# A shifted tensor-engine schedule in the first attention, and a two-layer loop written out

**Profiler page.** The page is one execution under the profiler, slowest core; times in us unless marked ns, Lnnn a source line. Parts: engine busy times, 40 slices in busy tenths (PEclk is TensorE's granted clock), DMA queues, the critical chain, the costliest instruction groups (busy, mean ns, idle before and its releaser), DMA issues. The chain is left out here.

```text
span 2283.7 us, 79402 instructions
## 1 busy us (share of the span) xinstructions
PE 2120.1 (93%) x28692; PEld 1624.4 (71%) x28692; DVE 1602.4 (70%) x3862; ACT 1190.1 (52%) x2449; POOL 941.3 (41%) x1551
## 2 busy tenths in 40 slices
PE   7899999999967999999999979869999999999799
PEld 4555555555535777777777769857777777777698
DVE  4777777777735777777777758657777777777586
ACT  2666666666643444444444448634444444444486
POOL 2555555555534333333333215433333333333155
PEclk6999999999957999999999989979999999999899
DMA  4000000000001111011111101111111111111011
GB/s 147 2 1 0 0 0 0 0 0 0 1 10 30 30 28 24 22 27 28 28 28 28 29 22 35 43 35 30 23 24 28 28 28 28 28 28 29 20 37 37
DMA packets 68463, 54.96 MB, mean 24 GB/s; under 512 B 7520, under 2 KB 66320, under 8 KB 68240
## 3 DMA queue, kind: packets, MB, share of 16 engines
q1 hardware_dynamic: 68368, 53.69, 9.5%
HBM read 11.73 MB, written 8.39 MB: 9 GB/s over the span
## 5 line engine op out<-in xcount | busy, mean ns | idle before, releaser
L858 POOL TENSOR_TENSOR b_unit_all<-b_rot_c,b_rot_s 128x256 f32<-128x256 f32 x512 | 387.0, 777 | 782.1 <-DVE b_rot_s L1132 474.5
L585 DVE TENSOR_REDUCE a_row_max<-quad 128x2 f32<-128x256 f32 (+1 forms) x512 | 261.4, 552 | 106.9 <-PE quad L427 101.2
L1244 ACT ACTIVATE b_sq_all<-bank 128x512 f32<-128x512 f32 x248 | 148.1, 597 | 354.3 <-PE bank L910 354.3
L296 POOL TENSOR_SCALAR_AFFINE_SELECT a_probs<-a_probs 128x256 f32<-128x256 f32 x512 | 195.9, 407 | 254.5 <-ACT a_probs L725 254.5
L1131 DVE TENSOR_TENSOR b_rot_c<-bank,b_tab_c 128x512 f32<-128x512 f32 x248 | 170.9, 689 | 174.9 <-ACT b_sq_all L1244 171.1
L725 ACT ACTIVATE a_probs<-quad 128x768 f32<-128x768 f32 x256 | 206.3, 806 | 158.6 <-PE bank L486 94.7
L1095 DVE TENSOR_REDUCE b_row_max<-quad 128x4 f32<-128x512 f32 (+1 forms) x256 | 198.7, 818 | 112.8 <-PE quad L961 112.8
L1225 ACT ACTIVATE b_probs<-quad 128x1280 f32<-128x1280 f32 x128 | 158.2, 1236 | 108.5 <-PE quad L991 108.5
L908 PE MATMUL bank<-b_hT_hi,b_w_qk_hi 128*128 128x256 f32 x496 | 166.5, 336 | 18.0 <-DVE b_rot_s L1132 14.0
L1132 DVE TENSOR_TENSOR b_rot_s<-bank,b_tab_s 128x512 f32<-128x512 f32 x248 | 168.4, 679 | 0.0
L1148 DVE TENSOR_TENSOR b_heads<-b_unit_all,b_rep 128x512 f32<-128x512 f32 x256 | 164.1, 682 | 0.0
(11 more groups left out here) (190 smaller groups left out, 5732.1 us busy)
## 6 DMA issues: line engine op xcount, KB each, us to landing
b_rep<-b_rn SPq DMA_DIRECT2D x256, 128.0 KB, 2.6
out<-c_res SPq DMA_DIRECT2D x64, 128.0 KB, 1.8
xa<-L_attn_x_dram SPq DMA_DIRECT2D x32, 128.0 KB, 2.1
b_sq_all<-b_w_qk_dram SPq DMA_DIRECT2D x3, 512.0 KB, 3.2
a_sel_raw<-a_sel_dram SPq DMA_DIRECT2D x1, 1024.0 KB, 7.9
b_sq_all<-b_w_v_dram SPq DMA_DIRECT2D x3, 256.0 KB, 3.8
b_w_o<-b_w_o_dram SPq DMA_DIRECT2D x3, 256.0 KB, 3.7
c_w<-c_w_dram SPq DMA_DIRECT2D x2, 342.0 KB, 3.3
```

What stands on the lines that cost most here:

```text
L296: nc.gpsimd.affine_select(out=diag, in_=diag, pattern=[[0, 2], [1, 128]], compare_op=ALU.is_ge, fill=0.0, base=0, channel_multiplier=-1).t ...
L585: nc.vector.tensor_reduce(row_maxs[par][:, i, h:h + 2], pair_s[:, :, cols], AX.X, ALU.max).then_inc(max_set, 1)
L858: nc.gpsimd.tensor_tensor(g["unit"][u][:, half, :], g["rot_c"][u % 2][:, half, :], g["rot_s"][u % 2][:, 1 - half, :], ALU.add).then_inc(s_ ...
L1244: nc.scalar.activation(g["sq"][u], unit_bank(s, u)[:].rearrange("p (a t) -> p a t", a=2), ACT.Square).then_inc(s_["squares"], 1)
```

**Starting point.**

| | before |
|---|---|
| median of 3 runs (lowest to highest) | 2293.73 us (2287.71 to 2298.01) |
| the profiled execution's own time | 2285.29 us |
| its span | 2283.7 us |
| mean granted clock of TensorE | 0.956 |
| PE, DVE, ACT, POOL busy, share of the span | 93%, 70%, 52%, 41% |
| PE busy in 300 to 600 us (first attention) | 275.06 of 300 us, clock 0.98 |
| PE busy in 900 to 1300 us (window attention, layer 0) | 397.86 of 400 us, clock 1.00 |
| PE busy in 1430 to 1440 and 1440 to 1450 us (MLP, layer 0) | 10.00 of 10 us, clock 1.00 |
| PE busy in 1480 to 1490 us (between the layers) | 1.28 of 10 us, clock 0.50 |

**Reference program.**

```python
x = x + attn(layernorm(x), W_qkv, W_out)          # 16 heads of 8, rope, causal over 256 tokens
x = x + ffn(layernorm(x), wqkv, ..., w2, b2)

def attn(x, W_qkv, W_out):
    q, k, v = split(x @ W_qkv.T)                  # 16 heads
    q, k = rope(q), rope(k)
    s = where(causal, q @ k.T / sqrt(8), -inf)
    return (softmax(s) @ v) @ W_out.T

def ffn(x, ...):
    for l in range(2):                            # DEPTH = 2
        h = shift_token(x)
        q, k, v = split(h @ wqkv[l])              # 8 heads of 64
        q, k = rotary_xpos(l2norm(q) * q_scale[l], l2norm(k) * k_scale[l])
        x = x + local_attention(q, k, v) @ wo[l]  # windows of 64, looks at the window before
        a, g = split((layernorm(shift_token(x)) * ln_g[l] + ln_b[l]) @ w1[l] + b1[l])
        x = x + (a * gelu(g)) @ w2[l] + b2[l]
    return x
```

**Modification.** In the first attention, on TensorE: `project_swapped` and `transpose_max` go from step 4 to step 3, that is to before pair 4 and not behind it; `place_max` of the first pair of chunks from 5 to 4; the third `weigh` from 6 to 5; `spread(p + 1, 0)` from 12 to 14, and the first half of `project_out` from 14 to 13. VectorE's `set_max` goes from step 4 to 3, ScalarE's first `set_slots` from 12 to 14. The layer loop is written out: layer 0 has no addition into `res` and no stores, layer 1 no loads of next weights and no tables made from them, and every `layer` is a constant.

```diff
--- before.py
+++ after.py
@@ -88,7 +88,7 @@
         m["half_stats"] = sb("half_stats", [128, 2, SEQS * TILES, 6])
         window_buffers(nc, ctx, window)
         mlp = mlp_buffers(nc, ctx, window)
-        with nc.Fori(0, DEPTH) as layer:
+        for layer in range(DEPTH):
             window_stage(nc, t, m, quad, banks, window, mlp, layer)
             mlp_stage(nc, t, m, banks, window, mlp, layer, out)
 
@@ -515,7 +515,7 @@
             def wait_constants(k):
                 if k == 0:
                     pe.wait_ge(w_qk_in, 16)
-                if k == 12:
+                if k == 14:
                     pe.wait_ge(sel_set, 1)
                     pe.wait_ge(const_in, 16 * N_CONST)
                     pe.wait_ge(const_set, 11)
@@ -526,8 +526,6 @@
                         wait_constants(k)
                     if k % 2 == 0:
                         scores(p, k, par)
-                    if k == 6 and live(p - 2):
-                        weigh(p - 2, 2, par)
                     if k == 6 and live(p + 1):
                         project_qk(p + 1, 1 - par)
                     if k == 8 and live(p - 2):
@@ -542,21 +540,21 @@
                     if live(p + 1):
                         if k == 1:
                             transpose_x(p + 1)
-                    if k == 4:
-                        if live(p - 1):
-                            transpose_max(p - 1)
-                        if live(p + 1):
+                        if k == 3:
                             project_swapped(p + 1, 1 - par)
                     if live(p - 1):
-                        if k in (5, 11):
+                        if k == 3:
+                            transpose_max(p - 1)
+                        if k in (4, 11):
                             place_max(p - 1, k // 11, 1 - par)
-                        if k == 13:
-                            weigh(p - 1, 0, 1 - par)
-                    if live(p - 2) and k in (14, 15):
-                        project_out(p - 2, k - 14)
-                    if live(p + 1):
-                        if k == 12:
-                            spread(p + 1, 0)
+                    if k == 5 and live(p - 2):
+                        weigh(p - 2, 2, par)
+                    if k == 13 and live(p - 1):
+                        weigh(p - 1, 0, 1 - par)
+                    if k == 14 and live(p + 1):
+                        spread(p + 1, 0)
+                    if live(p - 2) and k in (13, 15):
+                        project_out(p - 2, k // 15)
 
             periods(pe, period)
 
@@ -750,7 +748,7 @@
                         exp_head(s, h)
                     if k in (0, 2) and live(p):
                         set_slots(p, {0: 1, 2: 2}[k], par)
-                    if k == 12 and live(p + 1):
+                    if k == 14 and live(p + 1):
                         set_slots(p + 1, 0, 1 - par)
                     if k == 1 and live(p - 2):
                         invert_den(p - 2, 0)
@@ -1367,6 +1365,7 @@
     g = w
     s_ = w["sems"]
     N = SEQS * TILES
+    last_layer = layer == DEPTH - 1
     stats, mv, rb, rb_next = m["half_stats"], g["mv"], g["rb"], g["rb_next"]
 
     def count(seq, per_seq, unit=0):
@@ -1410,10 +1409,10 @@
                     pool.wait_ge(s_["xn"], count(p + 1, 4, 3))
                     nc.gpsimd.tensor_tensor(z[:, rows(p + 1), :], z[:, rows(p + 1), :],
                                             g["b_2"][:].unsqueeze(1).broadcast_to([128, TILES, D]), ALU.add).then_inc(s_["zb"], 1)
-                if live(p - 2):
+                if last_layer and live(p - 2):
                     pool.wait_ge(s_["z_set"], count(p - 2, 1))
                     if live(p - 4):
-                        pool.wait_ge(s_["stored"][par], landed(layer * SEQS + p - 4, par))
+                        pool.wait_ge(s_["stored"][par], landed(p - 4, par))
                     nc.gpsimd.tensor_tensor(g["res"][par][:], z[:, rows(p - 2), :], xa[:, rows(p - 2), :],
                                             ALU.add).then_inc(s_["res"], 1)
 
@@ -1421,22 +1420,24 @@
 
         @block.sync
         def _(sp):
-            load_weights(sp, t, window, 1)
+            if not last_layer:
+                load_weights(sp, t, window, layer + 1)
 
             def period(p, par):
-                if live(p - 2):
-                    sp.wait_ge(s_["res"], count(p - 2, 1))
+                if last_layer and live(p - 2):
+                    sp.wait_ge(s_["res"], p - 2 + 1)
                     if live(p - 4):
-                        sp.wait_ge(s_["stored"][par], landed(layer * SEQS + p - 4, par))
+                        sp.wait_ge(s_["stored"][par], landed(p - 4, par))
                     sp.sem_inc(s_["sp_held"], 1)
                     dst = out[bass.ds(p - 2, 1)] if not isinstance(p, int) else out[p - 2:p - 1]
                     sp.dma_start(dst.rearrange("n (t p) d -> p (n t) d", p=128), g["res"][par][:]
                                  ).then_inc(s_["stored"][par], 16)
 
             periods(sp, period)
-            for par in range(2):
-                sp.wait_ge(s_["stored"][par], landed(layer * SEQS + SEQS - 2 + par, par))
-                sp.sem_inc(s_["sp_held"], 1)
+            if last_layer:
+                for par in range(2):
+                    sp.wait_ge(s_["stored"][par], landed(SEQS - 2 + par, par))
+                    sp.sem_inc(s_["sp_held"], 1)
 
         @block.tensor
         def _(pe):
@@ -1566,7 +1567,7 @@
                 scaled_tables(nc, window, p)
 
             def period(p, par):
-                if isinstance(p, int) and p in (0, 1):
+                if not last_layer and isinstance(p, int) and p in (0, 1):
                     next_weights(p)
                 if live(p - 2):
                     dve.wait_ge(s_["down_mm"], count(p - 2, 1))
```

**Forecast.** TensorE was taken to bound the first attention only in part, with masks waiting twice a period for row maxima. From 2293.7 us, plus 22 for the attention, minus 4 at the layers' end: about 2312 us, range 2282 to 2330.

**After the run.** The kernel now needs 0.67% less time.

The changed kernel takes 2274.46 us (median of 5 runs, 2271.77 to 2278.74), the kernel before 2288.64 us in the runs that it was compared with. The ratio is 0.9933, with a 95% interval of 0.9907 to 0.996. The forecast was 2312 us in a range of 2282 to 2330; it missed, and on the wrong side. The ratio puts the gain at 9 to 21 us of the 2289.

A forecast was written before the change was run, and what follows sets the result against it.

The forecast's parts named there:

- the attention's sum: First attention, differences between masks added over a period: +1.1 us, some 30 us over 30 periods; 22 entered the forecast.
- pair 2: First attention: receives the swapped projection and transposes, 1.42 us; the projection waits for xT, so mask 4 moves +1.2 us.
- pairs 4 and 6: First attention: lose the moved work and fall from 5.2 us to about 4.6, where VectorE limits them: -0.6 us.
- pair 12: First attention: loses about 0.2 us a period.
- pair 14: First attention: slots of the spread are copied only after this pair's exponential, so the next mask comes +0.7 us later.
- slack: First attention: perhaps half of the some 30 us over 30 periods is lost to slack that was not followed.
- Both late terms: First attention: xT late for the swapped projection, mask 4 +1.2 us; slots copied late, the next mask +0.7 us.
- the last addition and store: End of layer 0's MLP: the next stage started behind them; without them about 3 us go.
- the loop's jump: Between the layers: writing out the loop saves perhaps 1 us more.
- The way to the other side: xT and copied slots arrive in time, evened filling removes most of two waits, layers' end adds: about 2278 us; faster 0.2.

**Why the forecast of a slower kernel was wrong.**

The changed kernel is faster by 0.7% (ratio 0.9933, 0.9907 to 0.996), and the largest part of it that the traces show is the gap between the two layers, which fell from 8.2 to 1.7 us. Written out alone, the layers made the kernel 12 us faster (ratio 0.9947, 0.9925 to 0.9969, so 7 to 17 us). The profiles place 6.5 us of this in the gap. Another 1.2 us in the MLP of layer 0 are the clock, which fell within the last matmuls of that MLP in the one execution and behind them in the other. They do not go with the loop: with the loop kept and the new schedule this MLP took 124.2 us, with the layers written out and the early half of the schedule alone 125.8. The rest of the 12 us is not placed. The schedule alone made the kernel 6 us faster (0.9973, 0.9952 to 0.9993), although it lengthens the steady period of the attention; the gain that the traces show for it is drops of TensorE's clock that no longer come. The two single gains add up to 18 us, the whole was 14 to 15; that is within the intervals.

The forecast had the change at +18 us, and the measured one is -14. Of these 32 us 15 lie in the attention's sum (22 us of loss forecast, 7 measured), 7 to 10 in the drops of the clock, which it left out, and 2.5 in the gap (4 forecast, 6.5 measured). What is left, 5 to 7 us, is no more than the interval of the measured gain, 9 to 21 us, leaves open.

**The attention's sum was mis-sized: +1.1 us a period was forecast, +0.24 was measured** (19.06 to 19.3 us). The forecast went through the pairs of heads, from one mask to the next, and the traces give each of its terms (one period each; they differ by up to 0.1 us between periods):

| stretch | before | after | difference | forecast |
|---|---|---|---|---|
| pair 2, which receives the swapped projection | 2.04 | 3.06 | +1.0 | +1.2 |
| pairs 4 and 6, which lose it | 5.64 | 4.29 | -1.35 | -0.6 |
| pair 12 | 2.74 | 2.63 | -0.1 | -0.2 |
| pair 14, behind which the slots are now copied | 2.05 | 2.70 | +0.65 | +0.7 |

Three terms hold within 0.2 us. The step that failed is pairs 4 and 6, forecast at -0.6 and measured at -1.35. I had taken their length before as 5.2 us, which is twice the 2.58 us of pair 4; the masks that I had read ended with that of pair 6. Read further, the masks of pairs 4 and 8 start at 414.99 and 420.63 us, so it is 5.6 us. The mask of pair 8 before, and the same one after the change, where that of pair 4 is at 402.12:

```profile
420.63 0.38 PE L462 MATMUL quad<-a_mask_q,identb 128*128 128x256 bf16 x2
...
406.41 0.39 PE L462 MATMUL quad<-a_mask_q,identb 128*128 128x256 bf16 x2
```

Before, VectorE had `set_max`, `add_max` and the rotation between its reductions, and TensorE's transposed scores waited for `add_max` (5.8 us in all, from 130 to 600 us); after the change that wait is gone, and `set_max` lies ahead of the reduction. And their length after was 4.3, not the 4.6 that I had built from VectorE's durations. Both errors go the same way. The forecast had made some 30 us of the sum, 1.1 in 30 periods, and said that half of it may be lost to slack, which would be 15 or 16; it entered 22. Measured, 0.24 times 28 is 7 us.

**Both late terms were right in kind.** The copied slots do come too late: the first mask of each period waits 0.79 us for them, 19.0 us from 130 to 600 us. With `spread`, its copies and the output projection put back and the rest of the change kept, the period fell from 19.3 to 18.77 us and the kernel to 2265.52 us, 9 us below the whole change. With the other half put back instead (the swapped projection, the transposes and `set_max`, the first `place_max`, the third `weigh`), the period was 19.56 us and the gain was gone (ratio to the kernel before 1.0007, 0.9988 to 1.0025). So the schedule is one good half, -0.3 us a period, and one bad half, +0.5 us.

**The clock was left out of the sum.** The page before showed a granted clock of 0.98 in 300 to 600 us, and I had read it as full. Behind it are drops from 2.4 to 1.2 GHz of some 3.4 us each, every one of which lengthens its period from 19.06 to about 20.5 us, so 1.4 us. Five lay in the first profile of the kernel before, seven in the second, six in the kernel with the old attention and the layers written out, where one drop lasted 6.8 us and lengthened its period by 2.7 us. In the five profiles with a changed schedule, whole or half, there is none. At 5 to 7 drops that is 7 to 10 us, which pays for the longer period (7 us) and leaves 0 to 3 us. The schedule alone measured 6 us, with an interval of 2 to 11; whether anything else in it gains is not shown.

Why they come only in the old schedule stays open. That they come with a TensorE that is busier, or one that is idler, is refuted: from 100 to 600 us it is busy 90.97 to 92.10 us in each 100 us in the three profiles with the drops, and 88.42 to 88.80, 89.80 to 90.71 and 93.36 to 93.70 in three schedules without. Nor is TensorE's load just ahead enough: in the stretch before a drop it was busy 2.86 us (208.90 to 212.30 us), and in the changed kernel a like stretch shows 2.86 us too (215.60 to 219.00) and no drop follows. In the kernel before itself, the same place one and two periods later (229.46 to 232.86 and 248.50 to 251.90 us) shows 2.85 and 2.86 us, and no drop follows either. Whether the length of the period is what matters was not tried by itself. The Trainium skill, "TensorE: Matmul & The Clock Gate", section "Why this matters for your kernels", advises against long idle gaps of TensorE. By that rule alone this attention should keep its clock; the trace shows more than the rule, since TensorE's longest wait there was 0.6 us before the change, and the drops came all the same.

**The gap between the layers was half seen.** Forecast were 3 us for the last addition and store and perhaps 1 us for the loop's jump, a figure that no row had given. With the stores kept and the layers written out the gap was 4.7 us, without both 1.7, before 8.2. So the stores are 3.0 us, as forecast; the loop is 3.5 us. The trace before had shown most of it: the copy that TensorE needed began at 1482.09 us, and its transposes at 1485.73 us under "issue", with nothing that the profile could name. Written out, 0.54 us lie between the two, 3.1 us less. The Trainium skill, "Advanced Engine Details and Errata", section "Control Flow Timing", gives some 51 ns for a branch and 108 ns for a compare and branch; so the branch alone would be far from 3.5 us. What else the loop does at its end no run here separates.

**What was right besides:** nothing inside the MLP depends on the stores. TensorE is busy 10.00 of 10 us there before and after (1430 to 1440 and 1440 to 1450 us), and the MLP of layer 0 takes 124.6 us with the stores kept and with none. The way to the other side that the forecast had named, xT and slots in time, is not what happened (0.24 and 0.79 us of waiting a period); that its 2278 us lay near is luck.

**What to carry to other kernels.**

When work moves between the steps of a pipeline, price every step from one mask, or other marker, to the next over a whole period and one step more, in the trace; a step that is only half printed should not be filled in by estimate. A move that joins two halves is worth taking apart: here one half gave 0.3 us a period and the other took 0.5, and the kernel with the good half alone and the layers written out was the fastest of all, 2265.52 us. A mean clock of 0.97 or 0.98 in a busy stage is no rounding: look for single periods that are longer than the others, and compare the period's regular length and its exceptions separately.

**What the chip showed that I had not expected.**

- TensorE's granted clock fell to half for about 3.4 us (once 6.8), again and again, in a stage where it was busy 91 to 92% of the time with no wait over 0.6 us, always 10.1 to 10.4 us behind the swapped projection of a period of 19.06 us, and up to seven periods in succession. In five profiles of schedules of 18.77, 19.3 and 19.56 us it never did.
- The end of a loop over layers cost TensorE 3.5 us: 8.2 us between the layers with the loop and the stores, 4.7 with the stores alone. The profile puts the wait down to "issue" alone.
- 4.19 MB of stores beside a full TensorE cost nothing that shows: the MLP of layer 0 took 124.6 us with and without them.
- The unchanged kernel ran from 2278.53 to 2303.86 us. In its two profiles TensorE's clock stayed at the lower level until 55 and until 83 us; the fourth swapped projection began at 68.8 and at 74.4 us, and the period behind it took 19.15 and 22.20 us.
